# A Mamba block with eight experts: ScalarE's silu of xc issued ahead of the gate's silu and of its waits

### What does this kernel compute?

```python
xn = _layernorm(x)                                   # x: 8 x 256 x 128, float32
# s: selective state space block, 256 channels, 16 states
xr = xn * rsqrt(mean(xn * xn) + eps) * norm_w
xi, z = split(xr @ W_in)                             # 256 channels each
xc = silu(causal_conv(xi, conv_w, 4 taps) + conv_b)
dt, B, C = split(xc @ W_x, [64, 80])
dt = softplus(dt @ W_dt + b_dt)
h[t] = exp(dt * A) * h[t-1] + (dt * xc) * B          # scan over 256 tokens
y = (sum over states of h * C + D_skip * xc) * silu(z)
s = xn + y @ W_out
# g: 8 experts, top 2, hidden size 256
g = silu(sum over e of score[e] * (relu(xn @ W1[e] + b1[e]) @ W2[e] + b2[e]))
return x + s * g
```

### What was edited?

In `silu(k)` the silu of the chunk's convolution (`xv` to `xc`) is issued first and waits only for the copies of `xv`. The silu of chunk 0's gate (k = 1 only), the wait for the gate's copies and, from k = 2 on, the wait for the fill of `o` stand behind it. The instructions and their sizes are the same.

```diff
             def silu(k):
 
                 act.preload_act_table_set("silu_and_others")
+                wait_all_emptied(act, ("xc0", "xc1"), k)
+                act.activation(xc[:, k % 2], xv[:, :, :], ACT.Silu).then_inc(silu_done, 2)
                 if k == 1:
                     wait_all_emptied(act, ("z0", "z1"), 0)
                     act.activation(sz[:, 0], sz[:, 0], ACT.Silu).then_inc(sz_done, 2)
-                wait_all_emptied(act, ("z0", "z1", "xc0", "xc1"), k)
+                wait_all_emptied(act, ("z0", "z1"), k)
                 if k >= 2:
                     wait_filled(act, "o", k - 2)
-                act.activation(xc[:, k % 2], xv[:, :, :], ACT.Silu).then_inc(silu_done, 2)
                 act.activation(sz[:, k % 2], zr[:, :, :], ACT.Silu).then_inc(sz_done, 2)
                 if k >= 2:
                     silu_of_experts(k - 2)
```

### What does the profiler show before the change?

The page is one execution under the profiler, slowest core; times in us unless marked ns, Lnnn a source line. Parts: engine busy times, 40 slices in busy tenths (PEclk is TensorE's granted clock), DMA queues, the critical chain, the costliest instruction groups (busy, mean ns, idle before and its releaser), DMA issues. The chain is left out here.

```text
span 287.8 us, 4288 instructions
## 1 busy us (share of the span) xinstructions
PE 263.2 (91%) x1239; PEld 135.1 (47%) x1239; DVE 264.2 (92%) x322; ACT 227.3 (79%) x444; POOL 241.6 (84%) x204
## 2 busy tenths in 40 slices
PE   6999989699999899779999999789999999997991
PEld 3633434254646453236554734127456555553461
DVE  5599999739999999999999996999999999999994
ACT  1387896999978876999998956999886875895830
POOL 5408996758999996759999999899999997999784
PEclk9999999999999999999999999799999999999999
DMA  5939772033038104733075007561068840000002
GB/s 173 295 85 206 157 168 48 7 89 72 7 83 183 32 0 110 181 80 81 17 166 121 0 2 173 120 143 19 7 148 190 204 118 2 0 0 1 3 1 73
DMA packets 18631, 25.65 MB, mean 89 GB/s; under 512 B 6456, under 2 KB 11951, under 8 KB 18608
## 3 DMA queue, kind: packets, MB, share of 16 engines
q1 hardware_dynamic: 17986, 24.71, 36.6%
q0 software_dynamic: 192, 0.52, 0.8%
q10 hardware_dynamic: 430, 0.14, 0.2%
HBM read 8.13 MB, written 1.31 MB: 33 GB/s over the span
## 5 line engine op out<-in xcount | busy, mean ns | idle before, releaser
L437 POOL TENSOR_TENSOR hc<-hs,Ct 128x1024 f32<-128x1024 f32 x63 | 148.6, 2373 | 10.9 <-DVE hs L989 10.8
L989 DVE TENSOR_TENSOR_SCAN hs<-dec,pdbu 128x1024 f32<-128x1024 f32 x64 | 144.1, 2275 | 0.9 <-ACT dec L636 0.4
L636 ACT ACTIVATE dec<-rep,negA 128x512 f32<-128x512 f32 x126 | 86.9, 724 | 4.5 <-DVE hs L989 2.3
L975 DVE TENSOR_TENSOR pdbu<-rep,px 128x1024 f32<-128x1024 f32 x62 | 73.5, 1217 | 7.3 <-PE px L1227 5.4
L1270 PEld LDWEIGHTS px<-w,hT 128*128 128x128 f32 x512 | 59.8, 192 | 14.7 <-ACT hT L769 6.2
L1264 PE MATMUL px<-xnT,w 128*128 128x512 f32 x128 | 63.7, 613 | 1.6 <-DVE pdbu L975 0.7
L1270 PE MATMUL px<-w,hT 128*128 128x128 f32 x512 | 63.3, 279 | 1.6 <-ACT hT L769 1.2
L769 ACT ACTIVATE hT<-px,cols 128x512 f32<-128x512 f32 x64 | 43.7, 693 | 6.2 <-PE px L1264 6.1
L576 POOL TENSOR_TENSOR acc<-acc,ysc 128x512 f32<-128x512 f32 x29 | 38.6, 1330 | 5.0 <-ACT ysc L758 4.8
L758 ACT ACTIVATE ysc<-px,score 128x128 f32<-128x128 f32 x116 | 32.8, 367 | 12.0 <-PE px L1270 11.8
L1142 PE MATMUL py<-hc,rsel 128*32 128x512 f32 x252 | 36.0, 605 | 0.0
(11 more groups left out here) (184 smaller groups left out, 292.8 us busy)
## 6 DMA issues: line engine op xcount, KB each, us to landing
rep<-dt_u SPq DMA_DIRECT2D x116, 128.0 KB, 2.4
Ct<-bc_rows SPq DMA_DIRECT2D x16, 256.0 KB, 5.0
w<-in_L_ffn_W SPq DMA_DIRECT2D x1, 1024.0 KB
x_sb<-in_L_attn_x SPq DMA_DIRECT2D x1, 768.0 KB, 5.6
out<-xn SPq DMA_DIRECT2D x3, 256.0 KB, 2.8
rep<-dt_u POOLq DMA_DIRECT2D x4, 128.0 KB, 3.9
win<-in_L_attn_W_in SPq DMA_DIRECT2D x1, 256.0 KB, 2.9
bc_rows<-dtp SPq DMA_DIRECT2D x4, 64.0 KB, 1.6
```

Of the source, the lines that this page charges most:

```text
L437: eng.tensor_tensor(hc[:, n % HC_RING], hs[:, n % HS_RING], Ct[:, k % 2, j:j + 1, :].to_broadcast([P, 2, CH]), ALU.mult).then_inc(hc_last ...
L636: act.activation(dec[:, n % DEC_RING, i, :], rep[:, q, 0, :], ACT.Exp, scale=negA[:, q, j:j + 1])\
L975: dve.tensor_tensor(pdbu[:, at:at + 2, :], rep[:, 2 * pair:2 * pair + 2, 1, :], B[:, None, :].to_broadcast([P, 2, CH]), ALU.mult).then_inc ...
L989: dve.tensor_tensor_scan(hs[:, n % HS_RING].rearrange("p b t -> p (b t)"), dec[:, n % DEC_RING].rearrange("p b t -> p (b t)"), pdbu[:, at: ...
```

### How fast was the old version?

| | |
|---|---|
| median of 3 runs | 290.88 us (290.44 to 292.39) |
| the profiled execution's own time | 289.59 us |
| its span in the trace | 287.8 us |
| DVE busy | 264.2 us (92%) |
| PE busy | 263.2 us (91%) |
| POOL busy | 241.6 us (84%) |
| ACT busy | 227.3 us (79%) |
| granted TensorE clock, mean | 0.992 |

### Did it help?

New time over old: 0.9952, so close to no change.

The changed kernel took 290.25 us (median of 20 executions, 288.85 to 292.05), the kernel before 291.10 us (20 executions, 290.38 to 293.60). The ratio is 0.9952, with a 95% interval of 0.9933 to 0.9971. The change made the kernel faster by 0.48%, about 1.4 us. That is the distance of the means, 290.14 and 291.54 us; the medians alone lie 0.85 us apart.

What follows compares the result with a forecast made beforehand. The prediction took ScalarE to bound the stretch at k = 1. With gain 0 at k = 1 and 2 and nothing relaxed at k = 3, the sum stayed 290.88 us, forecast as 290.9 us, range 289.7 to 292.0 us.

Steps and rivals of the forecast that it cites:

- the moved waits of the two later chunks: Silu steps k = 2 and 3: k = 2's wait was over before, k = 3's last copy is xc's own; gain 0.
- xc comes 0.96 us sooner at k = 1: Swapped silus at k = 1: xc done 0.96 us sooner, TensorE's dt product starts near 55.43 us instead of 56.39 us.
- none of this reaches VectorE: At k = 1, ScalarE starts the copy to dtp at 59.01 us without idle time; VectorE's 4.83 us wait ends unchanged.
- ScalarE is what bounds this stretch: At k = 1, up to the copy to dtp: ScalarE's work is neither less nor sooner, so an earlier product only waits longer.
- 0 of the 0.96 us: Gain claimed at k = 1: none of the 0.96 us by which xc is done sooner shortens the kernel.
- VectorE's wait follows TensorE: Rival at k = 1: the 4.83 us wait follows TensorE, time 289.9 us; no chance given for it alone.

### Why the forecast of no change was wrong: the clock's falls were not in the sum

**The main cause.** The gain comes from TensorE's granted clock in the silu step of the second chunk of tokens (k = 1). Before the change TensorE stands idle 2.45 us there, waiting for xc, ahead of the dt product (xc times W_x). In three of the four traced executions with 2.40 or 2.45 us of idle time the granted clock then fell to 0.50 (1.2 of 2.4 GHz), between 1 us before and 1 us after the dt product's start, and that product ran slow, 2.98 to 3.61 us instead of 1.93 us. From the first silu of this step to xc's silu of the next chunk the four traces without the fall took 64.86 to 64.97 us, the three with it 65.81 to 66.28 us. Over all executions the change raised the mean clock from 0.9818 to 0.9876. With xc made first the idle time is 1.51 us, and in the two traced executions with it (the other one with 1.50 us) the clock stayed at 1.00 there. The shortest proof is two kernels: with the changed order kept on ScalarE but TensorE's start held back to where it was, the gain was gone (ratio to the kernel before 0.9992, interval 0.9958 to 1.0027); with the order of before and 1.98 us of useless products put into TensorE's idle time, there was a gain (0.9957, 0.9928 to 0.9987; the change itself has 0.9952).

**Step by step.** The prediction said that the moved waits of the two later chunks (k = 2 and 3) are worth nothing. That was right: with the new order there alone the ratio was 1.0012 (0.9978 to 1.0047), and with it at k = 1 alone 0.9952 (0.9921 to 0.9983).

It said that xc comes 0.96 us sooner at k = 1 and TensorE's product starts with it, near 55.43 us. That was right: counted from ScalarE's first silu the product started after 1.20 us instead of 2.14 us, 0.94 us sooner.

It said that none of this reaches VectorE, because ScalarE is busy without a break until it copies the product, and that VectorE's wait of 4.83 us ends where it did. At the full clock that was right: 4.83 us before, 4.84 us after. The kernel with the new order at k = 1 alone and the kernel before were traced with the same falls of the clock elsewhere, and both have a span of 287.8 us.

**The step that failed** is the one from there to the end: "ScalarE is what bounds this stretch", with a gain of "0 of the 0.96 us". It holds only while TensorE runs at its full clock. The product ended at 58.32 us, and ScalarE came for it at 59.01 us; the slack was 0.69 us. At the lower clock the product takes 2.98 to 3.61 us instead of 1.93 us, which is 1.05 to 1.68 us more and beyond the slack. Then ScalarE waits for TensorE ahead of the copy (0.30, 0.68 and 0.89 us in three traces; in the first of them another 0.58 us ahead of the next product's copy), and VectorE's wait is 5.97, 5.73 and 5.93 us. One fall lengthens VectorE's wait by 0.90 to 1.14 us, and VectorE is the busiest engine. The prediction did name, as its rival, that VectorE's wait follows TensorE; it made it one case for every execution, at 289.9 us, and did not see that the clock decides it from one execution to the next.

The traced execution of the kernel before had no fall at k = 1, so no row of that stretch showed the cost, and it was luck which execution was traced. But a sign was there. The profiled execution took 289.59 us, below the fastest of the three times given (290.44 us), and the times spread over 2 us. The page also shows a fall elsewhere, between 184 and 188 us. The prediction took the spread for the width of its range and not for a cost that comes and goes, and that a change of TensorE's idle time can make rarer. The measured 290.25 us does lie in its range of 289.7 to 292.0 us, but that is owed to a range as wide as the spread that it left unexplained, not to the mechanism.

**Does the size fit?** In the three traces with the fall at k = 1 the clock lost is (1 - clock) x length, summed over windows of 2 us: 2 x (0.13 + 0.50 + 0.23) = 1.72 us for the kernel before, and 1.70 us for the other two. Spread over a span of 289 us one such fall lowers the mean clock by 0.0059. Between the kernel before (0.9818 over 35 executions) and the changed one (0.9876 over 20) lie 0.0058. By this estimate the change saves about one fall per execution, worth 0.90 to 1.14 us by VectorE's wait and 0.84 to 1.42 us by the longer stretch; measured were 1.4 us, with an interval of 0.8 to 1.9 us (0.0029 and 0.0067 of 291 us). The two agree, but the kernel before timed against itself differed by 0.2% and 0.0033 in mean clock, so the count of falls is rough.

**What stays open.** That the clock never falls at k = 1 after the change is not shown: one trace each of the changed kernel, of that with the new order at k = 1 alone and of that with the filled idle time had none there. How often it falls, and where, is known only for traced executions. Nor is it shown that 1.5 us of idle time is safe: in five of the seven traces the clock also fell behind the 2.04 us that TensorE waits for xc at k = 3, and in the changed kernel's own trace between 124 and 128 us, in the silu step of k = 2, where TensorE waits 1.71 us for xc and 1.66 us for dtp. The change leaves those steps as they were. The fall at k = 2 explains that trace's span (288.3 us, before 287.8 us): from xc's silu of k = 2 to that of k = 3 it took 64.09 us, and the kernel before 63.07 us. Whether the earlier product would also shorten a fall's cost, by 0.96 us more slack, was not tried apart. The kernel with the filled idle time has no such slack; its gain, 0.43% by the ratio and 0.29% by the plain means against 0.48%, leaves the size of that part open.

The Trainium skill, TensorE: Matmul & The Clock Gate, in Part 1 under "What's actually happening", says that "the default state is throttled, and activity releases the throttle". A second trace of the kernel before agrees: with TensorE idle for the 2.45 us up to 56.03 us it was at a clock of 0.50 between 56 and 58 us, and back at 1.00 between 60 and 62 us, once products ran without a break. The first trace of the same kernel kept 1.00 over the same idle time. The same page of the Trainium skill, under "Loop structure matters more than you think", says that the loop nest determines whether the matmuls stay at the full clock. Here it was the order of two silus on another engine, with the loops unchanged, that moved TensorE's mean clock from 0.9818 to 0.9876.

### What carries over to other kernels?

A wait of TensorE that is hidden at the full clock can still cost time: compare the slack behind the product with what the product takes at the lower clock, and ask of every idle stretch of TensorE whether the clock falls in it in some executions. When the given times spread more than the effect looked for, or lie above the profiled execution, the trace may be of the lucky kind; the mean clocks of many executions then tell more than one timeline. To test it, fill the idle time with products that nobody reads, and hold TensorE back in the changed kernel: the two kernels separate the clock from the order of the work.

### What was not expected of the hardware?

The same instructions with the same 2.45 us of idle time met a full clock in one execution (VectorE's wait 4.83 us) and a clock of 0.50 in another (5.73 us). The fall need not come while TensorE is idle. In the kernel with the new order at k = 2 and 3 alone the clock was still 1.00 from 54 to 56 us, with TensorE idle; the product began at 56.41 us, and the clock was 0.50 from 58 to 60 us, with TensorE busy all the time.
